# Graph network kernel: the first layer's normed pairs are transposed a chunk later, and its setup, weight loads and end are put in another order

### What does this kernel compute?

```python
h = relu(layernorm(x))
# layer 0
neigh = segment_sum(h[src] * edge_weight[:, None], dst) / max(degree, 1)[:, None]
x = x + h @ W_self.T + b_self + neigh @ W_neigh.T + b_neigh
# layer 1, its edge network
d = gelu(layernorm(edge_attr_3 @ Wd1 + bd1) * g1 + b1)      # "mlp1", "gelu1"
d = gelu(layernorm(d @ Wd2 + bd2) * g2 + b2)                # "mlp2", "squares2", "norms2", "gelu2"
```

### Which lines change?

The setup on VectorE is put in another order: the attribute work comes first, with the first two messages in it, and the work on the other weights and the count operands comes after. The 24 row loads of `Wd1` and the two of `attr_w` are issued by ScalarE, not SyncE. The buffers for the attributes are cleared by GpSimd. In the loop, `mlp2` has two buffers; the first half of a normed pair is transposed in the odd chunk and the second half in the next even one; the scan of the chunk before is transposed out ahead of the edge network's work; and `UNITS` lets the edge network run ahead of the chunks from chunk 44 on. On VectorE, picks, count and message (for the chunk two ahead, as before) stand ahead of the norm.

```diff
+UNITS = {c: [c] for c in range(44)} | {44: [44], 45: [45, 46], 46: [47], 47: [48, 49], 48: [50], 49: [51], 50: [52], 51: [53]}
-        mlp2 = a(2 * CH)
+        mlp2 = [a(2 * CH) for _ in range(2)]
@@ SyncE, setup
-            for n in range(NPARTS):
-                for half in range(2):
-                    for r in range(NA):
...
-                        sp.dma_start(Wd1[first:first + (NPARTS - 1) * 2 * NA + 1:2 * NA, half, :],
-                                     row.partition_broadcast(NPARTS)).then_inc(S("weights loaded"), 16)
-            sp.dma_start(attr_w[:, 0:3, :], T["L1_gnn_Wd1"].partition_broadcast(128)).then_inc(S("weights loaded"), 16)
-            sp.dma_start(attr_w[:, 3, :], T["L1_gnn_bd1"].partition_broadcast(128)).then_inc(S("weights loaded"), 16)
@@ ScalarE, setup
+            act.dma_start(attr_w[:, 0:3, :], T["L1_gnn_Wd1"].partition_broadcast(128)).then_inc(S("attr weights loaded"), 16)
+            act.dma_start(attr_w[:, 3, :], T["L1_gnn_bd1"].partition_broadcast(128)).then_inc(S("attr weights loaded"), 16)
+            act.wait_ge(*stage("consts cleared"))
+            for n in range(NPARTS):
+                for half in range(2):
+                    for r in range(NA):
...
+                        act.dma_start(Wd1[first:first + (NPARTS - 1) * 2 * NA + 1:2 * NA, half, :],
+                                      row.partition_broadcast(NPARTS)).then_inc(S("attr weights loaded"), 16)
@@ GpSimd, setup
+            for t in xs:
+                pool.memset(t[0:NPARTS * 32, :], 0.0).then_inc(S("consts begun"), 1)
@@ TensorE, setup
-            pe.wait_ge(*stage("weights ready"))
+            pe.wait_ge(S("weights loaded"), 16 * (6 + 3))
@@ TensorE, l0_mlp1
+                if n == 0:
+                    pe.wait_ge(*stage("weights ready"))
@@ TensorE, l0_norm_transpose
-                if k == 0:
-                    pe.wait_ge(S("norms2 made"), i + 1)
+                pe.wait_ge(S("norms2 made"), i + 1)
@@ TensorE, loop
+            def l0_unit(u):
+
+                i, k = u // 2, u % 2
+                if i < NIT:
+                    l0_mlp1(i, k)
+                if k == 0 and i >= 2:
+                    l0_norm_transpose(i - 2, 1)
+                if k == 1 and i:
+                    l0_norm_transpose(i - 1, 0)
+                if k == 1 and i < NIT:
+                    l0_mlp2(i)
+
             for c in range(NCH):
-                i, k = c // 2, c % 2
                 if c in FETCHED[0]:
                     l0_in(c)
-                l0_mlp1(i, k)
-                if k == 0:
-                    if c:
-                        l0_out(i - 1, 1)
-                        l0_norm_transpose(i - 1, 0)
-                else:
-                    if i:
-                        l0_norm_transpose(i - 1, 1)
-                    l0_mlp2(i)
-                    l0_out(i, 0)
+                if c:
+                    l0_out((c - 1) // 2, (c - 1) % 2)
+                for u in UNITS[c]:
+                    l0_unit(u)
                 if COUNTED <= c < COUNTED + NB:
                     l0_count(c)
...
             l0_out(NIT - 1, 1)
-            for k in range(2):
-                l0_norm_transpose(NIT - 1, k)
+            l0_norm_transpose(NIT - 1, 1)
@@ ScalarE, loop: evacuate, gelu1, gelu2 and squares2 follow the same order
@@ VectorE, loop
                 l0_scan(c)
-                if c and c % 2 == 0:
-                    norms2(c // 2 - 1)
                 l0_picks_after(c)
-                l0_onehots_after(c)
                 if COUNTED <= c < COUNTED + NB:
                     l0_counted(c)
-                l0_ends(c)
                 if c + 2 in FETCHED[0]:
                     l0_message(c + 2)
-            norms2(NIT - 1)
+                for u in UNITS[c]:
+                    if u % 2 == 0 and u:
+                        norms2(u // 2 - 1)
+                l0_onehots_after(c)
+                l0_ends(c)
```

More of the change, by code:

```diff
@@ L185, in build @@
                 "z activated a", "z activated b"),
-            "DVE": ("first row cleared", "x cleared", "consts cleared", "h0 made a", "h0 made b", "src converted", "indices made", "keep rows made", "index parts made", "weights ready", "count operands made",
-                "attr combos made", "attr parts made", "h0 split", "ends made", "rowidx made", "span parts made", "rows indexed", "x self added", "L0 merged a", "L0 merged b",
+            "DVE": ("first row cleared", "x cleared", "consts cleared", "h0 made a", "h0 made b", "src converted", "indices made", "keep rows made", "index parts made", "attr combos made", "attr parts made", "weights ready",
+                "count operands made", "h0 split", "ends made", "rowidx made", "span parts made", "rows indexed", "x self added", "L0 merged a", "L0 merged b",
                 "h1 made a", "L0 merged c", "h1 made b", "h1 made c", "h1 split", "span columns made", "merge diffs made", "L1 tail merged", "h2 made a",
@@ L314, in build @@
         dst_pm, dst_prev, dst_hi, prev_hi = (a(HC).bitcast(I32) for _ in range(4))
-        early = arena[:, 2 * CH:10 * CH]
-        iota_row = early[:, 0:NB * 128].bitcast(I32)
+        early = arena[:, 2 * CH:12 * CH]
         attr_parts = early[0:NROW, 0:NPARTS * NA * CH // 2].bitcast(BF16) \
@@ L344, in build @@
         parts[0], onehot[0] = parts[1], [*onehot[1][0:2], ea3_r[:, :], *onehot[1][2:]]
+        iota_row = spare[:, 0:NB * 128 // 2].bitcast(U16)
         rowb = [spared(CH).bitcast(U16) for _ in range(2)]
@@ L455, in _ @@
                                            (WNEIGH, T["L0_gnn_W_neigh"])))
-            for n in range(NPARTS):
-                for half in range(2):
-                    for r in range(NA):
-                        first = n * 32 + half * NA + r
-                        row = T["L1_gnn_Wd1"][r, :] if r < 3 else T["L1_gnn_bd1"]
-                        sp.dma_start(Wd1[first:first + (NPARTS - 1) * 2 * NA + 1:2 * NA, half, :],
-                                     row.partition_broadcast(NPARTS)).then_inc(S("weights loaded"), 16)
-            sp.dma_start(attr_w[:, 0:3, :], T["L1_gnn_Wd1"].partition_broadcast(128)).then_inc(S("weights loaded"), 16)
-            sp.dma_start(attr_w[:, 3, :], T["L1_gnn_bd1"].partition_broadcast(128)).then_inc(S("weights loaded"), 16)
             for n in range(0, BROWS, 32):
@@ L550, in _ @@
             sp.wait_ge(S("attr parts stored"), 6 * 16)
+            sp.wait_ge(S("consts begun"), 2 + 3)
             for i in range(3):
@@ L554, in _ @@
                 store_scan(0, c // 2, c % 2)
-                if c % 2 and c // 2 + 3 < NIT:
-                    load_attrs(c // 2 + 3)
+                for u in UNITS[c]:
+                    if u % 2 and u // 2 + 3 < NIT:
+                        load_attrs(u // 2 + 3)
                 if c + 5 in MULTIPLIED[0] and MULTIPLIED[0].index(c + 5) + 2 < len(MULTIPLIED[0]):
@@ L871, in l0_norm_transpose @@
                 for j in range(J):
-                    last = nc.tensor.transpose(P[:, 4, j::J], mlp2[:, k * CH + j * 128:k * CH + (j + 1) * 128],
+                    last = nc.tensor.transpose(P[:, 4, j::J], mlp2[i % 2][:, k * CH + j * 128:k * CH + (j + 1) * 128],
                                                ident[:, :])
@@ L1212, in evacuate @@
                     .then_inc(S("evacuated", k), 1)
+            act.dma_start(attr_w[:, 0:3, :], T["L1_gnn_Wd1"].partition_broadcast(128)).then_inc(S("attr weights loaded"), 16)
[4 more added lines that the diff above has]
+                    for r in range(NA):
+                        first = n * 32 + half * NA + r
+                        row = T["L1_gnn_Wd1"][r, :] if r < 3 else T["L1_gnn_bd1"]
+                        act.dma_start(Wd1[first:first + (NPARTS - 1) * 2 * NA + 1:2 * NA, half, :],
+                                      row.partition_broadcast(NPARTS)).then_inc(S("attr weights loaded"), 16)
             copy(wgt[:, :, :].rearrange("p j r -> p (j r)"), P[:, 1, 0:J * NROW],
@@ L1234, in squares2 @@
                 act.wait_ge(S("mlp2 made"), i + 1)
-                nc.scalar.activation(mlp2, PF[:, 2 * CH:4 * CH], ACT.Square).then_inc(S("squares2 made"), 1)
+                nc.scalar.activation(mlp2[i % 2], PF[:, 2 * CH:4 * CH], ACT.Square).then_inc(S("squares2 made"), 1)
             def gelu2(i, k):
@@ L1291, in _, with l0_unit @@
                 l0_onehots_after(c)
-            for c in range(NCH):
[L1293 to L1303, removed]
+            def l0_unit(u):
+                i, k = u // 2, u % 2
+                if i < NIT:
+                    gelu1(i, k)
+                if k == 0 and i >= 2:
+                    gelu2(i - 2, 1)
+                if k == 1 and i:
+                    gelu2(i - 1, 0)
+                if k == 1 and i < NIT:
+                    squares2(i)
+            for c in range(NCH):
+                if c:
+                    evacuate(0, (c - 1) // 2, (c - 1) % 2, 6)
+                for u in UNITS[c]:
+                    l0_unit(u)
                 l0_onehots_after(c)
```

(57 more changed lines are left out.)

### Where does the old version spend its time?

One profiled execution on the slowest core, in us unless ns is written; L12 is line 12 of the kernel. 1 busy time (PEld: TensorE's weight loads), 2 busy tenths in 40 slices (PEclk: granted clock), 3 DMA queues, 4 the chain that ended last, 5 costly groups with the idle time before them and its releaser, 6 DMA issues.

```text
span 2086.4 us, 21952 instructions
## 1 busy us (share of the span) xinstructions
PE 1470.6 (70%) x6734; PEld 1171.8 (56%) x6734; DVE 1524.3 (73%) x2375; ACT 926.5 (44%) x1203; POOL 1278.8 (61%) x1317
## 2 busy tenths in 40 slices
PE   0077777777755777777776169999985529999990
PEld 0065656666654455555554157777764317887880
DVE  6856666755655588999898677777758657999992
ACT  0134333344422877677763125555536513444430
POOL 4875556667323576777775547777760217777765
PEclk9988888889876788888898579999995559999995
DMA  3633333333222355565555324444445413434332
GB/s 80 145 84 94 91 94 95 89 106 100 90 80 69 87 181 178 182 188 184 170 177 169 88 52 96 98 94 95 92 103 167 138 24 78 100 96 112 97 91 52
DMA packets 231963, 229.75 MB, mean 110 GB/s; under 512 B 109004, under 2 KB 177245, under 8 KB 231597
## 3 DMA queue, kind: packets, MB, share of 16 engines
q1 hardware_dynamic: 186285, 160.43, 25.7%
q0 software_dynamic: 41824, 54.35, 12.6%
q10 hardware_dynamic: 3744, 13.63, 1.7%
HBM read 125.54 MB, written 102.73 MB: 109 GB/s over the span
## 4 chain that ended last, share of the span: by engine, by line
PE 33%; POOL 26%; DVE 20%; issue 12%; DMA 3%; ACT 3%; SPq 2%; DVEq 0%; POOLq 0%; ACTq 0%
POOL gathered L706 22%; PE psum L1081 13%; PE psum L908 6%; PE psum L861 4%; POOL arena L743 4%; DMA gathered<-table,idx 2%; DVE scan_ring L1798 2%; DVE spare L2136 1%; DVE scan_ring L2136 1%; PE psum L1028 1%; DVE spare L1814 1%; DVE rs L1775 1%; PE psum L1173 1%; DVE arena L1781 1%; PE psum L872 1%
## 5 line engine op out<-in xcount | busy, mean ns | idle before, releaser
L706 POOL DMA_INDIRECT gathered<-table,idx x1184 | 1157.1, 977 | 569.3 <-issue 364.0
L1814 DVE COPY_PREDICATED spare<-spare,psum 64x512 f32<-64x512 uint8 x360 | 265.1, 736 | 149.6 <-ACT spare L1474 110.0
L1081 PE MATMUL psum<-rounded 128*128 128x512 f32 x1144 | 273.9, 396 | 19.8 <-DVEq L1863 19.8
L1081 PEld LDWEIGHTS psum<-rounded 128*128 128x128 f32 x1144 | 213.4, 190 | 63.8 <-DVEq L1863 20.2
L743 POOL DMA_INDIRECT arena<-scan,rowidx x75 | 79.3, 1057 | 196.1 <-DMA scan<-ea 94.7
L1474 ACT ACTIVATE spare<-psum 64x512 f32<-64x512 f32 x82 | 48.4, 590 | 294.9 <-PE psum L1081 294.5
L1826 DVE TENSOR_SCALAR_CACHE_REDUCE rounded<-spare,rowcol 128x1024 fp32r<-128x1024 uint16 x138 | 169.8, 1267 | 0.2
L1798 DVE TENSOR_TENSOR_SCAN scan_ring<-keep,scan_ring,psum 128x512 f32<-128x512 uint8 x42 | 53.7, 1279 | 132.6 <-PE psum L884 129.5
L872 PE MATMUL psum<-ident,arena 128*128 128x128 f32 x208 | 46.3, 364 | 113.1 <-DVE arena L1781 111.8
L1081 PE MATMUL psum<-rounded_keep 128*128 128x512 f32 x456 | 122.0, 417 | 0.0
L908 PE MATMUL psum<-rounded 128*128 128x512 f32 x364 | 112.0, 461 | 1.9 <-DVE spare L1814 1.9
(11 more groups left out here) (334 smaller groups left out, 3359.9 us busy)
## 6 DMA issues: line engine op xcount, KB each, us to landing
scan<-ostage SPq DMA_DIRECT2D x130, 256.0 KB, 2.3
scan<-arena SPq DMA_DIRECT2D x52, 512.0 KB
gathered<-table,idx POOLq DMA_INDIRECT x1184
spare<-src_row SPq DMA_DIRECT2D x120, 128.0 KB, 3.4
d_mlp<-arena ACTq DMA_DIRECT2D x26, 512.0 KB, 2.6
arena<-d_mlp SPq DMA_DIRECT2D x52, 256.0 KB, 3.0
maxima<-arena SPq DMA_DIRECT2D x52, 256.0 KB, 3.4
ea<-in_edge_attr SPq DMA_DIRECT2D x104, 128.0 KB
```

What stands on the lines that cost most here:

```text
L706: pool.indirect_dma_start(out=out[:, j, hf, :], out_offset=None, in_=tab[layer], in_offset=bass.IndirectOffsetOnAxis(ap=idx[:, j, hf * NCH ...
L1081: last = nc.tensor.matmul(P[:, bank + t, :], parts[layer][n][:, b:b + 2, :].rearrange("p b d -> p (b d)"), tile(layer, m, u)[:, hf * CH:(h ...
L1814: picked = v.copy_predicated(rows[m % 2][halves[hf], :], quarter[m % 2][halves[hf], q - 1, :], P[halves[q % 2], banks[q // 2], :])
```

### What were the times without the change?

| what | value |
|---|---|
| median of three runs | 2088.2 us |
| the profiled execution, its own time | 2088.27 us |
| its span in the trace | 2086.4 us |
| mean granted TensorE clock over the span | 0.853 |
| busy over the span: TensorE, VectorE, ScalarE, GpSimd | 70%, 73%, 44%, 61% |
| busy from 100 to 600 us (most of the first loop): TensorE, VectorE, ScalarE, GpSimd | 362.7, 307.8, 200.9, 290.6 us |
| granted clock in five stretches of 100 us from 100 us on | 0.88, 0.83, 0.85, 0.85, 0.85 |
| busy from 20 to 40 us (setup): VectorE, GpSimd | 5.9, 0.0 us |
| one pair's norm on VectorE, from the reduction's start to the product's end | 4.3 us |

### Faster or slower?

Faster: a run takes 3.8% less time than it did.

The changed kernel takes 2010.84 us, the median of 8 runs (2008.25 to 2012.94), beside 2088.86 us for the kernel before (8 runs, 2087.01 to 2093.62). The ratio is 0.9621, with a 95% interval of 0.961 to 0.9632. That is 3.8% faster; 2018 us was forecast, and the range of 1985 to 2050 us holds the time.

What follows compares the result with a forecast made beforehand. The prediction took a circle from scan to next scan to bound the first layer's loop, no engine being full, with a gather floor of 431 us close below. Gains of 50 + 14 + 5, about 70 us, gave 2018 us, range 1985 to 2050.

Steps and rivals of the forecast that it cites:

- The circle: First layer's loop: scan, norm, transposes, matmuls, second product, next scan set the pace; about 4 us a pair comes out.
- The clock: TensorE in the loop: denser work might draw the granted clock from 0.85 to 0.65, adding 110 us, about 2125 us.
- The sum: Whole kernel: gains of 50 + 14 + 5, about 70 us, taking 2088 to 2018 us.
- The loop: First layer's 52 chunks: net gain of 2 to 3 us a pair, 50 to 60 us for 26 pairs, counted as 50.
- The first step: TensorE in the loop: even chunk's one-hot matmuls and next chunk's transposes run beside the norm, saving about 4 us a pair.
- the second step: VectorE in the loop: picking, counting and making a message before the norm puts some 1.5 us a pair back.
- The floor of 431 us: GpSimd in the loop: 336 gathers, each 0.977 us and 0.307 us of issue, take 431 us against 500 now.
- the cap on the loop's gain: First layer's loop: GpSimd's gathers let it gain no more than about 70 us.
- Setup: Before the loop: table store goes at about 20 us without 24 weight loads; gathers start 15 us sooner, counted as 14.
- The end: End of the first layer's loop: last second product leaves the way to the last stored scan, gaining 5 us.

### Why was the prediction right, and which of its steps were not?

The time and the main cause were right; that the time came so close was in part luck, as the terms below show. The main cause of the 78 us is that TensorE transposes each normed pair one chunk later. With the new setup and the old loop the kernel took 2080.8 us; with the late transposes alone added to that, 2011.9 us. That is 66 us of 78 by the ratios to the kernel before (0.9948 and 0.9633). TensorE's wait for VectorE's norm product fell from 87.7 to 10.4 us between 105 and 500 us of those two kernels. What the traces show of it:

- **The circle.** Before, TensorE came to the transposes right after the scan from which VectorE goes on to a norm of 4.3 us, and stood still; the even chunk's one-hot products lay behind them. The timeline of the kernel before, on TensorE (start us, us, line, instruction, and in brackets what it waited for):

```profile
306.82 1.12 PE L872 MATMUL psum<-ident,arena 128*128 128x128 f32 x4 [4.93 <-DVE arena L1781]
...
309.10 4.74 PE L908 MATMUL psum<-rounded 128*128 128x512 f32 x16 [0.46 <-DVE spare L1814]
```

  The 16 one-hot matmuls read nothing of the norm. In this place their bank was also freed by picks that VectorE made behind the norm, until 309.0 us; at 285.9 us, behind another norm wait of 5.1 us, 16 of them ran with no wait of their own. The Trainium skill says in "PSUM — Partial Sum Buffer", section "Engine vs sequencer instructions", that matmuls start and complete in program order; the trace agrees, since in both places the one-hot matmuls ran only behind the transposes.
- **The clock.** The sum had no term for it; it was in the prediction only as a risk, that denser TensorE work would draw it down to 0.65. The sign was wrong. With denser work the granted clock was higher, 0.89 in the loop for 0.85, and the same matmuls took 334.3 us of busy time, not 368.9 us. Of the 72.6 us by which the loop is shorter, 34.6 us are busy time and 38.0 us idle time of TensorE. TensorE's idle stretches of over 3 us in the loop went from 20 (97.8 us together) to 8 (42.9 us). The two can't be had apart here: no run changed the waits and held the clock, so it is not shown how many microseconds the clock alone is worth.
- **The work itself.** VectorE, the busiest engine by the page at 73%, was busy for 1524.3 us before and 1520.9 us after. Nothing was taken from it.

The terms of the sum, one by one:

- **The loop, forecast as 4 us a pair off the circle and 1.5 us back on for having picks, count and message ahead of the norm.** The net of 2.5 us a pair is 65 us for 26 pairs; the prediction wrote 50 to 60 and counted 50. The first step was too large and the second had the wrong sign. The late transposes alone gave 66 us, 2.5 us a pair. Adding VectorE's new order took another 9 us off (ratio 0.9588 for 0.9633), and putting the old order back into the changed kernel cost 15 us, 2028.4 us. The first step took it that the delay hides the whole norm. It does so only where the chunk between holds one-hot products: where it holds none, TensorE still waits 4.2 to 5.7 us for the norm, five times between 120 and 456 us of the changed kernel. What the second step missed is that TensorE's next first product waits for the tally, which frees its PSUM bank, and the one-hot product for the picks: with the norm first these waits were 36.8 and 26.2 us, with it last 8.3 and 8.8 us, at the price of a norm wait of 62.7 us for 17.2. The sums of the three waits are alike (80.2 and 79.8 us), so that the shorter single stretches are what won the 9 us, through TensorE's busy time (340.9 us, then 334.4 us), is likely and not shown. Whether the new order gains anything without the late transposes was not tried. Together the loop's two steps gave 75 us against the 50 that were counted.
- **The floor of 431 us (336 gathers of 1.284 us), said to stand close below and to cap the loop's gain at 70 us.** It did not bind, and it was laid over the wrong stretch. The gathers don't begin with the loop: the kernel before had issued 39 of the 336 by its first scan, the changed one 47. The 289 that are left take 371 us at 1.284 us each, beside a loop of 432 us, and the last one ends at 483.9 us, 45 us ahead of the last scan's store. With 76 of the 336 gathers left out, 98 us of GpSimd's time, the kernel took 2007.7 us (ratio 0.9602, 0.9568 to 0.9637, which overlaps the 0.961 to 0.9632 of the whole change), and GpSimd waited 105.6 us instead of 17.5. The agreement of 431 with the loop's 432 us was chance, and the cap on the loop's gain had no ground.
- **Setup, forecast as 14 us.** It gave 11 us (ratio 0.9948, interval 0.993 to 0.9966) with the old loop kept; what its three parts (VectorE's order, the loads on ScalarE, the clears on GpSimd) gave apart was not tried. The table's store did leave some 15 us sooner once the 24 small loads of 0.65 us each were issued elsewhere (landed at 28.4 us, not 42.7). The prediction let nearly all of that through to the loop. By the time of the first one-hot product 11 us of it were left (95.0 for 105.9 us), and by the first scan only 6 us, 97.1 for 103.2 us: the chain of waits of the changed kernel then runs over VectorE's own setup work, busy for 18.6 of the 20 us from 60 to 80. The Trainium skill, "DMA: Bandwidth & Descriptors", section "Issuing engines are not separate DMA queues", says that using several issuing engines saves only the sequencer's time for issuing, usually small beside the DMA. That fits the trace in its first half. The second is no comfort for a row of small loads: no trace here has the time of one such load from issue to landing, but the 24 issues together held SyncE for 16.7 us, from 17.5 to 34.2 us, ahead of a store whose transfer took 5.0 us and for which the gathers waited.
- **The end, forecast as a gain of 5 us.** It is a loss of 9 us. With the edge network kept at one unit a chunk to the last, the kernel took 2000.9 us (ratio 0.9577 for 0.9621). The last second product did leave the way to the last store, as forecast. But to run ahead, two units share a chunk, the norm is wanted right after it is started, and in that place TensorE idles 6.25 us where it idles 0.26 us with one unit a chunk. The two chunks that hold two units cost 4.4 and 8.6 us by the start times of the scans, and the run-ahead gives 4 us back at the last store.

In one row of kernels, from the one before to the changed one, each differing from the next in one part, the steps are 11 us of setup, 66 of late transposes, 9 of VectorE's order, 2 (not to be told from none) of the earlier way out for the scans, less 9 for the end: 79 us (0.0379 of 2088.9 us). That sum must come out, since each step is the difference of two neighbours, and by the intervals of the ratios a step is sure only to some 4 to 8 us. The forecast of 70 us came from errors that partly cancelled: an overestimated circle, a cost that was a gain, a cap that did not bind, and an end that was a loss.

### What carries over to other kernels?

Where every engine runs a fixed order, look for the place where one engine asks for another's result in the same step in which that result is begun, and ask for it a step later, with the second buffer that needs. The delay hides only as much as the step between has work for: here a wait of 4.2 to 5.7 us stayed wherever the chunk of the norm had no one-hot products. The order on the producing engine is next: first what frees a bank or a buffer that the consumer needs now, then what it needs a step later. Don't run ahead by putting two such steps into one at the end of a loop without looking at the wait in between, for here it brought back the wait that the delay had taken away. And before an engine's rate is laid under a loop as a floor, count what it has already done when the loop starts; that such a floor is near doesn't show that the engine sets the pace.

### What did the runs show of the hardware that was not expected?

TensorE's busy time depends on its idle time. In the changed kernel these three stretches follow each other: busy before the wait for a norm, the wait itself, and the work right after it (busy us of each engine, then TensorE's granted clock, DMA share, GB/s):

```profile
443.00:448.80 5.80, 5.50 (x31) 4.72 (x30) 1.72 (x4) 2.53 (x4) 4.31 (x5) 1.00 0.13 26
448.80:455.90 7.10, 1.35 (x10) 0.99 (x10) 6.69 (x16) 4.38 (x6) 5.58 (x6) 0.82 0.84 251
455.90:461.20 5.30, 5.30 (x23) 4.99 (x23) 2.89 (x4) 0.78 (x1) 4.00 (x5) 0.59 0.18 37
```

The granted clock is 1.00 (2.4 GHz) while TensorE is busy, and 0.59 on average in the 5.3 us after 5.7 us of idling, so most of that stretch ran at the lower level of 1.2 GHz. Four transposes took 1.12 us there, and 0.60 us at the full clock. The Trainium skill, "TensorE: Matmul & The Clock Gate", section "What's actually happening", says that the throttled clock is the default and activity releases it; the rows agree. So a wait of 5 us costs more than 5 us. In the first loop TensorE's busy time fell by 34.6 us for the same matmuls when its idle time there fell by 38.0 us.
